# One pipeline for layer norm, transposes, projections and stores ahead of the attention scores

## The diff under test

The phases of constants, transposes and projections become one phase that takes a chunk from its rows to its stores; XH and XL now hold two chunks each, and the scratch of parts is indexed by the half of q or k. V is projected tile by tile between the halves of q and k. From the fourth chunk on, the thirteen loads of unit 0 (its sequence lies in the first two chunks) are issued one at a time between the stores. ScalarE makes the middle part of two of the four halves, VectorE of the other two. The decay tables are made at the head of the score stage, and the constants' casts go to GpSimd; the accumulator AO is allocated after this phase.

```diff
-def constants_phase(nc, x, x_in, slope, tab, tab_stored, X, ident, identb, mask_q, decays, kdec, bdec):
...
-def qkv_phase(nc, raw, XH, XL, q_parts, k_parts, v_rows):
...
+UNIT_SLOTS = 4
+NLOAD = 2 * len(QK_TERMS) + 1
+UNIT_AT = SEQ // CHUNK + 1
+def unit_loads(n, q_parts, k_parts, v_rows, QR, KR, V):
+    b, hg, u = n // (AH // HG), n % (AH // HG), n % UNIT_SLOTS
+    loads = []
+    for j, (tq, tk) in enumerate(QK_TERMS):
+        for parts, t, dst in ((q_parts, tq, QR), (k_parts, tk, KR)):
+            src = parts[t, hg * HG * AD:(hg + 1) * HG * AD, b * SEQ:(b + 1) * SEQ]
+            loads.append((dst[j * AD:(j + 1) * AD, u], src.rearrange("(h d) n -> d h n", d=AD)))
+    loads.append((V[:, u].rearrange("p t h d -> p t (h d)"),
+                  v_rows[hg, b * SEQ:(b + 1) * SEQ, :].rearrange("(t p) n -> p t n", p=P)))
+    return loads
+def attention_inputs_phase(nc, a, x, X, raw, q_parts, k_parts, v_rows, QR, KR, V, ident, identb, mask_q):
+    R, G8 = 2 * KD, CHUNKS
+    with Phase(nc, "inp") as ph:
         WH = ph.sb("WH", [P, KD, 3, D], F32R)
         WL = ph.sb("WL", [P, KD, 3, D], F32R)
...
+        rows = ph.sb("rows", [P, 2, TPC, D])
+        XH = ph.sb("XH", [P, 2, KD, CHUNK], F32R)
+        XL = ph.sb("XL", [P, 2, KD, CHUNK], F32R)
+        parts = ph.sb("parts", [P, R, TERMS, CHUNK], BF16)
+        rest = ph.sb("rest", [P, R, CHUNK])
+        vt = ph.sb("vt", [P, TPC, AH, VW])
+        TR = ph.ps("TR", [P, KD, CHUNK])
+        PQ = ph.ps("PQ", [P, R, CHUNK])
+        PV = ph.ps("PV", [P, 2, CHUNK])
...
+        XN = TILES // len(x_in)
+        HALVES = [(w, m) for w in range(2) for m in range(KD)]
         block = ph.block()
+        def tiles_of(g):
+            return range(g * TPC, (g + 1) * TPC)
+        def cols_of(g):
+            return slice(g * TPC, (g + 1) * TPC)
         @block.sync
         def _(sp):
+            first_unit = unit_loads(0, q_parts, k_parts, v_rows, QR, KR, V)
+            src = x.rearrange("(t p) n -> p t n", p=P)
+            for g, part_in in enumerate(x_in):
+                sp.dma_start(X[:, XN * g:XN * (g + 1), :], src[:, XN * g:XN * (g + 1), :]).then_inc(part_in, 16)
+                if g == 0:
+                    for n, w in enumerate(("Q", "K", "V")):
+                        sp.dma_start(raw[:, :, n, :], a[f"L0_attn_W_{w}"].rearrange("(k p) n -> p k n", p=P))\
+                            .then_inc(w_in, 16)
+            for g in range(CHUNKS):
+                for r, (w, m) in enumerate(HALVES):
+                    t = g * TPC + r
+                    sp.wait_ge(v_copied, t + 1)
+                    sp.dma_start(v_rows[:, t * P:(t + 1) * P, :].rearrange("g p n -> p g n"),
+                                 vt[:, r].rearrange("p (g h) d -> p g (h d)", g=AH // HG)).then_inc(v_stored[r], 16)
+                    sp.wait_ge(low, g * R + r + 1)
+                    sp.dma_start((q_parts, k_parts)[w][:, m * P:(m + 1) * P, g * CHUNK:(g + 1) * CHUNK]
+                                 .rearrange("t p n -> p t n"), parts[:, r]).then_inc(stored[r], 16)
+                    k = (g - UNIT_AT) * R + r
+                    if 0 <= k < NLOAD:
+                        to, source = first_unit[k]
+                        sp.dma_start(to, source).then_inc(unit_in, 16)
+                if g == UNIT_AT - 1:
+                    for r in range(R):
+                        sp.wait_ge(stored[r], 16 * SEQ // CHUNK)
+                        sp.wait_ge(v_stored[r], 16 * SEQ // CHUNK)
+            for r in range(R):
+                sp.wait_ge(stored[r], 16 * CHUNKS)
+                sp.wait_ge(v_stored[r], 16 * CHUNKS)
+            sp.wait_ge(unit_in, 16 * NLOAD)
+        @block.gpsimd
+        def _(pool):
...
+            for n in range(CHUNKS * R):
+                r = n % R
+                pool.wait_ge(rest_ready, n + 1)
+                if r % 2:
+                    pool.wait_ge(mid_act, n // 2 + 1)
+                else:
+                    pool.wait_ge(mid_dve, n // 2 + 1)
+                nc.gpsimd.tensor_tensor(parts[:, r, 2], rest[:, r], parts[:, r, 1], ALU.subtract).then_inc(low, 1)
         @block.scalar
         def _(act):
+            act.preload_act_table(ACT.Sqrt)
...
+            def make_rows(g):
+                if g >= 2:
+                    act.wait_ge(transposed, g - 1)
+                act.wait_ge(scale_ready, g + 1)
+                for j, t in enumerate(tiles_of(g)):
+                    ins = nc.scalar.activation(rows[:, g % 2, j, :], X[:, t, :], ACT.Identity,
+                                               bias=shift[:, t:t + 1], scale=rstd[:, t:t + 1])
+                ins.then_inc(rows_ready, 1)
+            def make_high(g):
+                if g >= 2:
+                    act.wait_ge(projected, (g - 1) * R)
+                    act.wait_ge(v_proj, (g - 1) * TPC)
+                act.wait_ge(transposed, g + 1)
+                nc.scalar.activation(XH[:, g % 2], TR[:], ACT.Copy).then_inc(high_ready, 1)
+            def top_part(g, r):
+                n = g * R + r
+                if g:
+                    act.wait_ge(stored[r], 16 * g)
+                act.wait_ge(projected, n + 1)
+                nc.scalar.activation(parts[:, r, 0], PQ[:, r], ACT.Copy).then_inc(top, 1)
+            def middle_part(g, r):
+                n = g * R + r
+                act.wait_ge(rest_ready, n + 1)
+                nc.scalar.activation(parts[:, r, 1], rest[:, r], ACT.Copy).then_inc(mid_act, 1)
+            def copy_values(g, j):
+                t = g * TPC + j
+                act.wait_ge(v_proj, t + 1)
+                if g:
+                    act.wait_ge(v_stored[j], 16 * g)
+                nc.scalar.activation(vt[:, j, :, 0:AD], PV[:, j % 2, 0:D].rearrange("p (h d) -> p h d", d=AD), ACT.Copy)\
+                    .then_inc(v_copied, 1)
+            roots(0)
+            make_rows(0)
+            roots(1)
+            act.wait_ge(w_in, 48)
             nc.scalar.activation(WH[:], raw[:], ACT.Copy).then_inc(wh_ready, 1)
+            make_high(0)
+            make_rows(1)
+            act.wait_ge(v_set, 1)
+            for g in range(CHUNKS):
+                if g + 2 < CHUNKS:
+                    roots(g + 2)
+                if g + 1 < CHUNKS:
+                    make_high(g + 1)
+                top_part(g, 0)
+                copy_values(g, 0)
+                top_part(g, 1)
+                copy_values(g, 1)
+                middle_part(g, 1)
+                top_part(g, 2)
+                copy_values(g, 2)
+                if g + 2 < CHUNKS:
+                    make_rows(g + 2)
+                top_part(g, 3)
+                copy_values(g, 3)
+                middle_part(g, 3)
         @block.vector
         def _(dve):
+            def variances(g):
+                if g % (XN // TPC) == 0:
+                    dve.wait_ge(x_in[g // (XN // TPC)], 16)
...
+            def make_low(g):
+                dve.wait_ge(high_ready, g + 1)
+                nc.vector.tensor_tensor(XL[:, g % 2], TR[:], XH[:, g % 2].bitcast(F32), ALU.subtract)\
+                    .then_inc(low_ready, 1)
+            def remainder(g, r):
+                n = g * R + r
+                if g:
+                    dve.wait_ge(low, n - R + 1)
+                dve.wait_ge(top, n + 1)
+                nc.vector.tensor_tensor(rest[:, r], PQ[:, r], parts[:, r, 0], ALU.subtract).then_inc(rest_ready, 1)
+                if r % 2 == 0:
+                    nc.vector.tensor_tensor(parts[:, r, 1], PQ[:, r], parts[:, r, 0], ALU.subtract).then_inc(mid_dve, 1)
+            variances(0)
+            scales(0)
+            variances(1)
+            scales(1)
             dve.wait_ge(wh_ready, 1)
             nc.vector.tensor_tensor(WL[:], raw[:], WH[:].bitcast(F32), ALU.subtract).then_inc(wl_ready, 1)
+            make_low(0)
+            variances(2)
+            for g in range(CHUNKS):
+                if g + 2 < CHUNKS:
+                    scales(g + 2)
+                if g + 1 < CHUNKS:
+                    make_low(g + 1)
+                for r in range(R):
+                    remainder(g, r)
+                    if r == 1 and g + 3 < CHUNKS:
+                        variances(g + 3)
         @block.tensor
         def _(pe):
+            def turn_over(g):
+                pe.wait_ge(rows_ready, g + 1)
+                if g:
+                    pe.wait_ge(low_ready, g)
+                for k in range(KD):
+                    for j in range(TPC):
+                        ins = nc.tensor.transpose(TR[:, k, j * P:(j + 1) * P], rows[:, g % 2, j, k * P:(k + 1) * P],
+                                                  ident[:])
+                ins.then_inc(transposed, 1)
+            def project(g, r):
+                w, m = HALVES[r]
+                if g:
+                    pe.wait_ge(rest_ready, (g - 1) * R + r + 1)
+                    if r % 2 == 0:
+                        pe.wait_ge(mid_dve, ((g - 1) * R + r) // 2 + 1)
                 s = 0
```

(203 more changed lines are left out.)

26 lines of the change are left out of this document (5 added, 21 removed).

## What the kernel has to compute

```python
def _layernorm(x, axis=-1, eps=1e-05):
    m = jnp.mean(x, axis=axis, keepdims=True)
    v = jnp.var(x, axis=axis, keepdims=True)
    return (x - m) / jnp.sqrt(v + eps)

# first attention: B, T, D = 4, 1024, 256; H, h = 16 heads of 16
def proj(W):
    return (x @ W.T).reshape(B, T, H, h).transpose(0, 2, 1, 3)
q, k, v = proj(W_Q), proj(W_K), proj(W_V)
scores = jnp.einsum('bhqd,bhkd->bhqk', q, k) / jnp.sqrt(jnp.float32(h))
scores = jnp.where(causal_mask, scores, -jnp.inf)
p = jax.nn.softmax(scores, axis=-1)
o = jnp.einsum('bhqk,bhkd->bhqd', p, v)
return o.transpose(0, 2, 1, 3).reshape(B, T, D) @ W_O.T

# linear attention, with s the slope of a head
q_decay = jnp.exp(-s * arr)
diag_decay = jnp.where(idx >= 0, jnp.exp(-s * idx), 0.0)

x = x + _L0_attn_ref(_layernorm(x), ...)
```

## Where the time went without the edit

| | before |
|---|---|
| time, median of 3 (us) | 3046.66 |
| profiled execution, its own time (us) | 3047.91 |
| span of that execution (us) | 3046.1 |
| TensorE busy | 2747.5 us, 90% |
| VectorE busy | 1689.1 us, 55% |
| ScalarE busy | 1387.8 us, 46% |
| GpSimd busy | 811.3 us, 27% |
| mean granted TensorE clock | 0.923 |

### Its profile

One profiled execution on the slowest core, in us unless ns is written; L12 is line 12 of the kernel. 1 busy time (PEld: TensorE's weight loads), 2 busy tenths in 40 slices (PEclk: granted clock), 3 DMA queues, 4 the chain that ended last, 5 costly groups with the idle time before them and its releaser, 6 DMA issues. The chain is left out here.

```text
span 3046.1 us, 51349 instructions
## 1 busy us (share of the span) xinstructions
PE 2747.5 (90%) x17834; PEld 2227.8 (73%) x17834; DVE 1689.1 (55%) x3263; ACT 1387.8 (46%) x2545; POOL 811.3 (27%) x812
## 2 busy tenths in 40 slices
PE   4689999979979999599999999999999999978573
PEld 4534444448758888499898989989898999967452
DVE  5378888826678888644444444444444444456321
ACT  5337777766658887533333333333333333324110
POOL 2412212210052222122222222222222222215675
PEclk7879999989989999699999999999999999975565
DMA  4875546230055454300000000000000000022476
GB/s 140 244 103 81 76 68 85 31 96 3 4 196 188 184 192 166 100 13 1 22 1 22 1 8 15 1 22 1 22 1 22 1 1 19 1 83 75 104 166 122
DMA packets 158678, 204.45 MB, mean 67 GB/s; under 512 B 17568, under 2 KB 134976, under 8 KB 149696
## 3 DMA queue, kind: packets, MB, share of 16 engines
q1 hardware_dynamic: 149904, 186.14, 23.2%
q0 software_dynamic: 8544, 15.22, 2.8%
HBM read 154.74 MB, written 50.78 MB: 67 GB/s over the span
## 5 line engine op out<-in xcount | busy, mean ns | idle before, releaser
L1725 POOL TENSOR_TENSOR lin_o2sum<-lin_o2sum,lin_o 128x512 f32<-128x512 f32 x128 | 183.8, 1436 | 1001.6 <-ACT lin_o L1762 1001.6
L747 DVE TENSOR_REDUCE score_pm<-score_SM 128x1 f32<-128x512 f32 (+3 forms) x608 | 364.3, 655 | 122.9 <-PE score_SM L616 73.0
L707 ACT ACTIVATE score_PR<-score_SE 128x512 f32<-128x512 f32 (+1 forms) x640 | 309.8, 557 | 105.3 <-PE score_SE L641 101.8
L1980 DVE TENSOR_TENSOR C_acc<-lin_OUT,C_acc 128x512 f32<-128x512 f32 x256 | 177.0, 692 | 266.5 <-PE lin_OUT L1842 264.8
L1963 DVE SCALAR_TENSOR_TENSOR lin_go<-lin_gT,lin_O 128x512 f32<-128x512 f32 x128 | 88.0, 687 | 411.2 <-PE lin_O L1878 377.3
L1745 ACT ACTIVATE lin_qT<-lin_PJ 128x512 f32<-128x512 f32 x129 | 77.0, 597 | 434.5 <-PE lin_PJ L1804 434.5
L1804 PE MATMUL lin_PJ<-C_XH,lin_WH 128*128 128x512 f32 x774 | 254.2, 410 | 13.7 <-DVE lin_WL L1919 13.7
L613 PE MATMUL score_SM<-score_KR,score_QR 96*128 96x512 bf16 (+3 forms) x768 | 229.9, 341 | 28.1 <-DMA score_V<-v_rows 25.3
L1804 PE MATMUL lin_PJ<-C_XL,lin_WH 128*128 128x512 f32 x774 | 241.5, 393 | 0.0
L1804 PE MATMUL lin_PJ<-C_XH,lin_WL 128*128 128x512 f32 x774 | 241.0, 393 | 0.0
L641 PE MATMUL score_SE<-score_QR,score_KR 99*128 99x512 bf16 (+3 forms) x768 | 210.4, 330 | 2.0 <-ACT score_PR L707 1.5
(11 more groups left out here) (357 smaller groups left out, 6790.8 us busy)
## 6 DMA issues: line engine op xcount, KB each, us to landing
experts_sq<-B_roots SPq DMA_DIRECT2D x64, 1024.0 KB, 4.7
score_QR<-q_parts SPq DMA_DIRECT2D x96, 128.0 KB
score_KR<-k_parts SPq DMA_DIRECT2D x96, 128.0 KB
kept_GU<-L_ffn_gate_up_proj SPq DMA_DIRECT2D x48, 192.0 KB
v_rows<-qkv_vt SPq DMA_DIRECT2D x32, 256.0 KB, 2.6
score_V<-v_rows SPq DMA_DIRECT2D x16, 512.0 KB
C_w<-L_attn_w_qkv SPq DMA_DIRECT2D x27, 256.0 KB
q_parts<-qkv_parts SPq DMA_DIRECT2D x16, 384.0 KB
```

Source lines behind the costliest of these rows:

```text
L707: nc.scalar.activation(PR[:, st % BUFS, h, 0:width], SE[:, e % RING, 0:width], ACT.Exp, scale=SCALE)\
L747: nc.vector.tensor_reduce(pm[:, n % 2, h0:h0 + nh, t, k0 // CHUNK], SM[:, count % RING, 0:nh * nk].rearrange("p (h k) -> p h k", h=nh), AX ...
L1725: nc.gpsimd.tensor_tensor(o2sum[:, c], o2sum[:, c], o2[:], ALU.add).then_inc(pool_sum, 1)
L1980: nc.vector.tensor_tensor(dst, OUT[:, half], dst, ALU.add).then_inc(dve_acc[half], 1)
```

## Timing with the edit

The edit saved 1.8% of the run time.

The changed kernel takes 2990.55 us (median of four runs, 2988.29 to 2992.82) against 3047.35 us (four runs) for the one before. The ratio is 0.9817, 95% interval 0.9805 to 0.9829: faster, and inside the predicted range. The profiled execution took 2990.76 us by its own time, its span is 2988.4 us.

What follows compares the result with a forecast made beforehand. Three serial phases, limited by waits, TensorE and stores in turn, were to overlap at 11 us a chunk. First score matmul at about 115 instead of 160.65 us: 46 us gained less 2 us, giving 3003 us, range 2988 to 3018 us.

Steps and rivals of the forecast that it cites:

- Start of projection: Front of the merged phase: projection should start near 18 us instead of 54.01 us, with the barrier ahead of it gone.
- 11 us a chunk: Merged phase: 10.3 us of TensorE work per chunk, taken as 11 us with handoffs; eight chunks end near 106 us.
- the price of the transposes: TensorE's eight transposes per chunk: 1.9 us, from 3.79 us for 16, within the 10.3 us of TensorE work.
- the allowance for handoffs: Merged phase, per chunk: handoffs were included in taking 11 us where TensorE's work came to 10.3 us.
- TensorE sets the pace: Merged phase, per chunk: TensorE's q and k matmuls 5.4 us, v matmuls 3.0 us and transposes 1.9 us, 10.3 us together.
- ScalarE's busy time: Merged phase: ScalarE was estimated to have some 9 us of work per chunk.
- DMA, about 8 us a chunk and 4 us more where the loads join: Merged phase: stores take about 8 us of DMA time per chunk, unit 0's loads about 4 us more in four chunks.
- The tail of 9 us to the first score matmul: After the chunks end near 106 us: last stores and barrier near 114 us, first score matmul at about 115 us.
- 1 to 3 us of delay from the decay tables: Score stage head: GpSimd's work on the moved decay tables may delay the first unit's maxima by 1 to 3 us.
- The way to a slower kernel: Merged phase: in-order queues couple engines, about 17 us a chunk; with a slower score-stage head, 3053 us; chance of slower 0.03.

## Review

### Why the prediction was right, and where its terms were off

The main cause is that projection, its stores and the transposes now run at the same time, and that the first unit is in place when the score stage opens. The first score matmul starts at 105.49 us instead of 160.65 us, and these 55.2 us are nearly the whole gain of 56.8 us. Experiments split them, in this order of steps: 22.95 us from transposing a chunk while the one before is projected (kernel with all transposes ahead, first score matmul at 144.30 us, against 121.35 us), 15.9 us from loading the first unit between the stores (loads put back: 121.35 us against 105.49 us, total 3007.03 us), 12.3 us from projecting and storing v among q and k (v put at the end as well: 156.58 us against 144.30 us) and 4.1 us from what is left, which no run took apart further: barriers, constants and the decay tables moved.

Point by point:

- **Start of projection, predicted 18 us: right.** It was 18.49 us. The chain of first load, statistics, rows, transpose and split stayed; the rest of the old 54.01 us was other chunks' work and barriers (with all transposes put ahead again, projection began at 48.90 us).
- **11 us a chunk: too much; this is the mis-sized term.** It took 9.86 us, which over eight chunks is 9 us of the 12.5 us by which the forecast of 3003 us missed 2990.55 us; 2 us more are the delay that was taken off for the decay tables and didn't come. Most of the error of 1.14 us a chunk, 0.8 us, is the price of the transposes. I took 1.9 us for eight of them from the kernel before, where they stood alone. Rows of the kernel before (first its timeline, then a window with the granted clock in the third column from the right):

```profile
28.27 1.97 PE L233 MATMUL lnA_tr<-ident,lnA_rows 128*128 128x128 f32 x8 [0.96 <-ACT lnA_rows L257]
```

```profile
28.20:30.30 2.10, 1.97 (x8) 1.57 (x8) 1.21 (x2) 0.95 (x2) 0.00 (x0) 0.50 0.01 4
```

  There the granted clock was 0.50, the lower of its two levels (1.2 GHz), after TensorE had idled between chunks. Among projections the same eight took 1.06 us at a granted clock of 1.00 (2.4 GHz). The Trainium skill, TensorE: Matmul & The Clock Gate, Part 1, says that the array's clock is gated to half while TensorE has been idle and released by its own work; the two rows fit that. Whether the idle time or the kind of work kept the clock low in the kernel before (from 12 to 48 us TensorE did nothing but transposes, 15.53 of 36 us), no run separates. The rest of the error is the allowance for handoffs: 0.7 us a chunk assumed, while TensorE idled 1.47 us in 40 us, 0.36 us a chunk. That idle time is one handoff, the wait for the rows that ScalarE makes for the next transposes: they were done at 58.38 us and the transposes began at 58.48 us.
- **TensorE sets the pace: right, but barely.** It was busy 19.26 of 20 us. With a third of v's matmuls left out the chunk shrank by 0.30 us of the 0.9 us taken from TensorE, and TensorE's idle time ahead of the transposes grew from 0.37 to 1.08 us: ScalarE and VectorE, each waiting for the other in program order, delivered the next rows only every 9.56 us. ScalarE's busy time, estimated at 9 us a chunk without a row behind it, was 7.8 us (15.78 of 20 us at 9.86 us a chunk); its order mattered, not its load.
- **DMA, about 8 us a chunk and 4 us more where the loads join: the first right, the second too much.** The share without loads was 0.86, 8.5 us of 9.86 us; with them it rose to 1.06, so by 2 us a chunk. The 137 GB/s that I took were those of loads running alone. With the loads put back behind the barrier the chunks took 9.87 us, so the loads cost the pace nothing; the phase was at most 2.1 us longer with them, 0.7 us of it ahead of the first load.
- **The tail of 9 us to the first score matmul: right.** From the last projection near 96.1 us it was 9.4 us.
- **1 to 3 us of delay from the decay tables: did not come.** The tables are now made at the head of the score stage, but from first score matmul to first exponentials passed 34.06 us in both kernels. Of the tables' work, GpSimd's last step ended at about 128.1 us and the maxima that it had to attend to were ready for it at 128.69 us, so the tables fitted in with half a microsecond to spare.
- **The way to a slower kernel, engines in order stopping each other for 17 us a chunk, did not come.** A chunk took 9.86 us, and ScalarE waited 3.1 us in all for stores between 20 and 100 us. The coupling was there all the same, in small: it is the 0.37 us a chunk for which TensorE waited for rows.

The profiled spans differ by 57.7 us, 2.5 us more than the first score matmul. The last stage, whose code is unchanged, took 186.2 us in the kernel before and 182.55 us after. The kernel before was profiled once, and its runs spread over 5.8 us; whether those few microseconds belong to the change stays open.

### What to carry to other kernels

Where consecutive phases are bound by different things (here waits between engines, then TensorE, then stores, then loads), count the load of each engine and of the DMA engines per chunk over all phases: the merged pipeline came close to the sum of its busiest engine, 9.5 us of TensorE's work for 9.86 us. Then follow the loop through the engines in their program order as well, since it can be next in line: with only 8.5 us of TensorE's work a chunk still took 9.56 us. And the DMA share is a poor bound near 1: 1.06 of 9.86 us would be 10.5 us, and it didn't set the pace. Price each instruction at the granted clock that it will have in its new surroundings, not the one of the row where it stood alone. And when a stage opens with a wait for its first loads, look for the earliest point at which their source is complete; in this phase, bound by TensorE, they cost at most 2.1 us and saved 17.9 us.

### What the runs showed of the hardware that was not expected

The first matmuls of the changed kernel ran at half pace although the windows print a granted clock of 1.00: the first pair of projections took 1.20 us at 18.49 us, a like pair 0.62 us from 22.03 us on, and the first eight transposes 1.94 us at 11.68 us against 1.06 us later.

```profile
11.60:13.80 2.20, 1.94 (x8) 1.57 (x8) 1.10 (x3) 1.55 (x3) 0.00 (x0) 1.00 1.10 349
...
38.70:39.90 1.20, 1.14 (x10) 1.13 (x11) 0.66 (x1) 0.71 (x2) 0.73 (x1) 1.00 1.01 331
```

At the very start of these traces the durations tell the clock better than that column does. The row from which the forecast priced the transposes is such a case: 16 of them in 3.79 us, at the pace of the lower clock, in a window that prints 1.00.

```profile
18.50:22.50 4.00, 3.79 (x16) 3.13 (x16) 2.13 (x12) 3.02 (x6) 0.00 (x0) 1.00 1.06 376
```

And code that an edit leaves alone can move by as much as a part of the change is worth: the kernel with all transposes ahead and the one with v at the end as well spent 10 to 11 us more in the experts' stage (394.9 and 394.5 us against 383.7 us), partly in ScalarE pauses of up to 5.8 us for which the profile names no cause. As the idle time ahead of the transposes shows, "issue" in the profile doesn't rule out a wait that stands in the code.
